# A two-layer gated cross-attention and expert kernel: an early Exp, reordered first attention bodies, and extra transposes in the second route

### What does this kernel compute?

```python
x = x + tanh(g_xattn[0]) * L0_xattn(layernorm(x), ctx, ctx, ...)   # 16 heads of 16
x = x + tanh(g_ffn[0])   * L0_ffn(layernorm(x), ...)    # 8 experts, top 2, gelu
x = x + tanh(g_xattn[1]) * L1_xattn(layernorm(x), ctx, mask, ...)
x = x + tanh(g_ffn[1])   * L1_ffn(layernorm(x), ...)    # 7 experts and a no-op one, top 2, relu

# attention
score = einsum('bhqd,bhkd->bhqk', q, k) / sqrt(16)
attn = einsum('bhqk,bhkd->bhqd', softmax(score), v)
# second router
weights = softmax(x @ router_w.T + router_b); topk_vals, topk_idx = top_k(weights, 2)
# the first 256 tokens of each expert go through it, in the order of the tokens
```

### Which lines change?

In both attentions ScalarE evaluates one Exp of one column into an unread buffer, right after it has scaled the output bias. In the first body, scores of chunks 1 and 2 are issued on TensorE ahead of the weighing of the chunk before; ScalarE takes the third Exp ahead of copying the first heads, and its key copies (`separate_keys`, `mask_keys`) stand earlier. In attention 1 four transposes of the identity follow `head_scores(1, 2)`. In the second route TensorE issues 46 transposes of the identity between the ranks and the token lists, and 48 behind the token lists.

```diff
--- before.py
+++ after.py
@@ -172,6 +172,7 @@
         bq, bk = sb("bq", [P, KC]), sb("bk", [P, KC])
         bv, bo, tgbo = sb("bv", [P, D]), sb("bo", [P, D]), sb("tgbo", [P, D])
         minus_half = sb("minus_half", [P, QT])
+        exp_unread = sb("exp_unread", [P, 1])
 
         ctx_raw = [sb(f"ctx_raw{i}", [P, KC, S]) for i in range(CB)]
         stats, mean_var = ([sb(f"{n}{i}", [P, QT, k]) for i in range(2)] for n, k in (("stats", 6), ("mean_var", 2)))
@@ -603,6 +604,7 @@
             def scale_bias():
                 act.wait_ge(wo_ld, 32)
                 act.activation(tgbo[:, :], bo[:, :], ACT.Copy, scale=tg).then_inc(tgbo_ready, 1)
+                act.activation(exp_unread[:, :], tanh_g[:, 0:1], ACT.Exp)
 
             if layer:
                 separate_keys(0)
@@ -618,13 +620,13 @@
                 mask_keys(2)
                 weight_high("wo")
                 inputs(2)
+                separate_keys(2)
                 maxima(0)
                 queries(2)
                 probabilities(0, 0)
                 probabilities(0, 1)
-                separate_keys(2)
+                probabilities(0, 2)
                 heads(0, 0)
-                probabilities(0, 2)
                 maxima(1)
                 inputs(3)
                 probabilities(0, 3)
@@ -643,16 +645,16 @@
                 weight_high("wo")
                 mask_keys(0)
                 separate_keys(1)
+                mask_keys(1)
                 inputs(2)
                 maxima(0)
                 queries(2)
                 probabilities(0, 0)
                 keys(2)
-                mask_keys(1)
                 probabilities(0, 1)
                 separate_keys(2)
+                probabilities(0, 2)
                 heads(0, 0)
-                probabilities(0, 2)
                 maxima(1)
                 inputs(3)
                 probabilities(0, 3)
@@ -1121,6 +1123,10 @@
             def fill_first(n):
                 keep_busy(pe, ps_st[:, 0, 0, 0:P], ident, n)
 
+            def fill_lin(n):
+                pe.wait_ge(q_evac, 2 * 3)
+                keep_busy(pe, ps_lin[:, 0:P], ident, n)
+
             def fill_last(n):
                 keep_busy(pe, ps_max[1][:, 0, 0:P], ident, n)
 
@@ -1179,16 +1185,18 @@
             head_scores(1, 1)
             scores(0, 0)
             head_scores(1, 2)
+            if layer:
+                fill_lin(4)
             keys(2)
             head_scores(1, 3)
+            scores(0, 1)
+            head_scores(1, 4)
             weigh_values(0, 0)
-            head_scores(1, 4)
-            scores(0, 1)
             head_scores(1, 5)
             values(2)
+            scores(0, 2)
             head_scores(1, 6)
             weigh_values(0, 1)
-            scores(0, 2)
             head_scores(1, 7)
             turn_heads(0, 0)
             x_transpose(3)
@@ -1517,6 +1525,9 @@
         def fill(n):
             keep_busy(pe, ps_rank[:, :, :].rearrange("p t e -> p (t e)"), ident, n)
 
+        def fill_rows(n):
+            keep_busy(pe, tiles["later_banks"][1][:, 0, 0:P], ident, n)
+
         def project_later(first, n):
             for u in range(first, first + n):
                 wait(pe, later_kept, u - KV_EARLY + 1 - len(tiles["later_banks"]))
@@ -1538,6 +1549,8 @@
 
         if layer == 0:
             project_later(KV_EARLY + KV_FIRST, KV_RANKED)
+        else:
+            fill_rows(46)
         for i in range(2):
             pe.wait_ge(tables_ready, i + 1)
             for t in range(TT):
@@ -1547,6 +1560,8 @@
         if layer == 0:
             done = KV_EARLY + KV_FIRST + KV_RANKED
             project_later(done, KV_UNITS - done)
+        else:
+            fill_rows(48)
 
     def dve_part(dve):
         if layer:
```

### What did one profiled run look like?

How to read it: one execution, slowest core, us unless ns; L and a number is a source line. 1 busy time by engine, 2 the same in 40 slices (tenths; PEclk the granted TensorE clock), 3 DMA queues, 4 the chain that set the end, 5 groups by cost and what they waited for, 6 DMA issues and landing times. The chain is left out here.

```text
span 811.3 us, 17023 instructions
## 1 busy us (share of the span) xinstructions
PE 737.0 (91%) x6704; PEld 617.0 (76%) x6704; DVE 584.7 (72%) x1181; ACT 468.0 (58%) x714; POOL 385.2 (47%) x375
## 2 busy tenths in 40 slices
PE   6999999999899999999999957899999998279995
PEld 6666776767799999999999956556666667269994
DVE  5777777672568999898898834767777833779972
ACT  3386666655267766667667623467766661535640
POOL 6464554131054767666666345535553130273633
PEclk9999999999999999999999988879999999579998
DMA  7010000001169878888888526000000002387732
GB/s 228 21 55 25 18 29 28 27 29 54 30 231 388 280 237 262 273 254 265 272 257 259 154 33 196 27 15 28 16 15 16 15 16 78 123 301 236 202 82 26
DMA packets 47695, 103.42 MB, mean 127 GB/s; under 512 B 9952, under 2 KB 38240, under 8 KB 39936
## 3 DMA queue, kind: packets, MB, share of 16 engines
q0 software_dynamic: 16800, 65.46, 27.2%
q1 hardware_dynamic: 30816, 36.87, 13.9%
HBM read 84.22 MB, written 17.83 MB: 126 GB/s over the span
## 5 line engine op out<-in xcount | busy, mean ns | idle before, releaser
L769 DVE TENSOR_REDUCE mx_a<-ps_max_a 128x2 f32<-128x512 f32 x256 | 164.3, 684 | 46.5 <-PE ps_max_a L1048 45.4
L580 ACT ACTIVATE prob_a<-ps_st_a 128x2048 f32<-128x2048 f32 x64 | 120.2, 1878 | 39.5 <-PE ps_st_a L1067 39.2
L89 PE MATMUL ps_h_e<-xe_t_e,w_e 128*128 128x256 f32 x368 | 106.2, 288 | 11.4 <-DVE xe_t_e L2115 11.4
L91 PE MATMUL ps_h_e<-xe_t_e,w_e 128*128 128x256 f32 x368 | 103.1, 280 | 0.0
L90 PE MATMUL ps_h_e<-xe_t_e,w_e 128*128 128x256 f32 x368 | 103.0, 280 | 0.0
L1048 PE MATMUL ps_max_a<-k_r_a,q_r_a 32*128 32x512 f32 x256 | 86.7, 525 | 5.8 <-DVE mx_a L769 2.7
L91 PE MATMUL ps_y_e<-w_e,h_early 128*128 128x256 f32 x312 | 86.7, 278 | 0.0
L1880 POOL DMA_INDIRECT xe_e<-normalised_weighted,token_of x53 | 63.9, 1206 | 45.9 <-DVE token_of L1736 28.2
L89 PEld LDWEIGHTS ps_h_e<-xe_t_e,w_e 128*128 128x128 f32 x368 | 70.4, 191 | 13.6 <-DVE xe_t_e L2115 13.6
L1067 PE MATMUL ps_st_a<-q_s_a,k_s_a 32*128 32x256 f32 x1024 | 79.8, 403 | 0.2
L1912 POOL DMA_INDIRECT x<-y_e,token_of x39 | 66.2, 1698 | 27.3 <-ACT y_e L1986 14.1
(11 more groups left out here) (310 smaller groups left out, 2059.9 us busy)
## 6 DMA issues: line engine op xcount, KB each, us to landing
w_raw_w<-L_w SPq DMA_DIRECT2D x14, 1024.0 KB, 5.6
normalised_weighted<-xr SPq DMA_DIRECT2D x16, 256.0 KB, 2.2
x_sb<-x SPq DMA_DIRECT2D x8, 256.0 KB, 3.8
ctx_raw_a<-ctx_t SPq DMA_DIRECT2D x8, 256.0 KB, 4.4
x_sb<-x SPq DMA_DIRECT2D x2, 1024.0 KB, 8.3
x<-x_sb SPq DMA_DIRECT2D x8, 256.0 KB, 2.5
later_values<-x_sb SPq DMA_DIRECT2D x8, 256.0 KB
ctx_raw_a<-later_values SPq DMA_DIRECT2D x8, 256.0 KB, 3.9
```

The lines of the kernel that those rows point to most:

```text
L89: pe.matmul(out, lhs[0], rhs[0], start=start, stop=False)
L91: return pe.matmul(out, lhs[0], rhs[1], start=False, stop=stop)
L580: act.activation(prob[n % 2][:, :, :, :], ps_st[:, :, :, :], ACT.Exp, scale=HD ** -0.5).then_inc(prob_ready, 1)
L769: dve.tensor_reduce(mx[:, q, h:h + HG + 1:HG], ps_max[j][:, :, :], AX.X, ALU.max).then_inc(max_done, 1)
```

### How long did it take before?

| what | before |
|---|---|
| median of 3 timed runs | 816.24 us (814.91 to 818.44) |
| profiled execution, its time | 813.01 us |
| its span | 811.3 us |
| TensorE busy | 737.0 us, 91% |
| VectorE busy | 584.7 us, 72% |
| ScalarE busy | 468.0 us, 58% |
| mean granted clock of TensorE | 0.961 of full |
| attention 1, steady bodies (560 to 580 us) | TensorE busy 19.44 of 20 us, clock 1.00 |
| experts 1, 716 to 720 us | TensorE busy 4.00 of 4 us, clock 0.50 |
| 28 transposes of the identity from 677.76 us, at clock 1.00 | 3.22 us |
| attention 0, first body: two Exps of 1.88 us | start at 41.39 and 47.12 us |

### What was expected?

It took TensorE to bound the steady bodies of both attentions. Attention 1's 4.7, attention 0's 0.2 and the second route's 0.6 us summed to 5.5 us, of which 5.2 were taken: 811.0 us, range 808.0 to 814.5.

### Did it help?

About level: a run takes 0.37% less time than it did.

The changed kernel takes 813.31 us (median of 10 runs, 810.65 to 815.07), the kernel before 816.17 us (10 runs, 813.82 to 818.44): ratio 0.9963 with a 95% interval of 0.9946 to 0.9980, so 2.9 us faster. In the profiled executions the spans are 809.4 and 811.3 us, 1.9 us apart.

What follows compares the result with a forecast made beforehand.

Steps and rivals of the forecast that it cites:

- the 0.5% that I had given 0.70: Whole kernel: the changed kernel faster by over 0.5%, chance 0.70; within 0.5% had 0.26, slower by over 0.5% 0.04.
- the other two (0.2 and 0.6 us): Terms of the sum besides attention 1: 0.2 us from attention 0, 0.6 us from the second route's second token group.
- The first body of attention 1 saves 4.7 us: Attention 1: load off the path, second scores directly behind the first Exp, later rounds gaining too; estimate 4.7 us.
- the second Exp came 3.7 us earlier: Attention 1, first body: second Exp put near 524 us instead of 527.65 us, 3.7 us earlier.
- near 3 us if the clock still fell: Attention 1: the lower estimate, near 3 us instead of 4.7 us, if TensorE's clock still falls.
- What the first body saves moves everything behind it: Both attentions: steady bodies are bound by TensorE, so the first body's saving moves everything behind it.
- The table load is on the path to the second scores, 1.3 us: Attention 1: first Exp waits for a 1.28 us table load; the change takes it off the path, 1.3 us.
- Attention 0 gains 0.2 us: Attention 0: no table load before the first Exp, TensorE nearly filled by key and value projections; 0.2 us allowed.
- The second token group halves, 0.6 us: Second route: the second group of token matmuls, 1.48 us at half clock, halves at full clock; 0.6 us earlier.
- The 46 transposes did what was forecast: Second route: some 18 at half clock, the rest at full, ending near 700.8 us, ahead of the second group's inputs.
- The 48 later transposes bring nothing: Second route: they end before the gathered rows arrive; 5 us idle leaves the first expert product at half clock, no gain.

### Why was the prediction right and where it missed?

Forecast: 811.0 us, 5.2 us faster, in a range of 808.0 to 814.5. Measured: 813.31 us against 816.17, 2.9 us faster (ratio 0.9963, 0.9946 to 0.9980). Direction and range held; the gain was overestimated by nearly a factor of two, and it is under the 0.5% that I had given 0.70. The range held in part by its width, for it took in every gain from 1.7 to 8.2 us: of the terms of the sum, attention 1 was too large and the other two (0.2 and 0.6 us) brought nothing.

**Main cause of the gain: the new order of the first body of attention 1, in which a chunk's scores are issued ahead of the weighing of the chunk before.** Every kernel with it is faster than the one before, the third of these only just: the whole change 0.9963, the attentions' parts without the route's transposes 0.9964, the order with four transposes but no early Exp 0.9982 (0.9964 to 0.9999), and without the four transposes 0.9953 (0.9936 to 0.9970). Without the order nothing is: the route's transposes alone 1.0005, the early Exp alone 1.0006, and the old order with its idle filled by 14 transposes 0.9989, each with an interval that holds 1. In the trace of the changed kernel the second scores directly behind the first Exp bring the second Exp from 9.1 to 5.4 us behind the first scores. Of these 3.7 us, 1.4 us are order and 2.3 us clock, for in two traces of the old order whose clock held up to there it stands at 6.8 us. Over the whole body the order is worth 1.35 us at full clock: 16.17 us in the new order and 17.52 us in the old one with its idle filled.

The timed runs agree with that size: compared at the same mean granted clock, three kernels with the new order lie 1.5 to 2.4 us below the kernel before, and the old order with its idle filled only 0.2 to 0.4 us (estimates from a line fitted to 92 runs, in which 0.01 of clock goes with 2.9 us). The rest of the gain goes with less time at half clock. In the traces attention 1 was at half clock for 6.8 us in all four kernels of the new order, for 6.8, 13.7, 13.7 and 20.5 us in those of the old one, and 6.8 us of it cost 1.8 to 2.0 us. That the new order itself brings this part is not shown: in the timed runs the new order with four transposes but no early Exp had a mean clock of 0.956, against 0.955 before. Nor were the parts of the order tried one by one (TensorE's scores, ScalarE's third Exp ahead of the head copy, the earlier key copies).

Step by step:

- *The first body of attention 1 saves 4.7 us.* Its trace saved more, 5.55 us (21.72 to 16.17), and the second Exp came 3.7 us earlier, as forecast. The mistake was to take the one trace's low clock (0.61 in 520 to 530 us) as a fixed cost of the old order. The same code took 18.44 us in another trace, with 3.4 us at half clock instead of 13.7. This is the mis-sized term: with the attentions' parts alone the kernel was 0.36% faster, 2.9 us (0.9964, 0.9949 to 0.9980), where the sum had 4.7 us for attention 1. The other figure that I gave for attention 1, near 3 us if the clock still fell, was met in size only, for in the first body the clock held.
- *What the first body saves moves everything behind it.* It held: at 6.8 us of half clock each, a body shorter by 1.35 us stands as 1.3 to 1.8 us at the end of attention 1 (165.04 us from the first scores in the old order, 163.21 to 163.70 in the new one). But in the changed kernel's trace 2.28 us came back there, as the clock fell to 0.50 at 561 to 568 us, and 1.29 us ahead of the first scores, where it fell at 496 to 500 us. Neither is bound to the change: with the route's transposes left out and all else the same, the second fall stood at 600 and 621 us and the first was absent (29.32 us to the first scores, 29.37 before); and the old order with the early Exp alone had the first (at 496 to 500 us).
- *The table load is on the path to the second scores, 1.3 us, and behind it come only the weighing and the scores.* Wrong: the path left out a wait. In the old order the weighing behind the first Exp stands behind a pair of head scores that waits for VectorE's statistics and reduction (TensorE released at 521.92 us, the pair done at 523.30, the Exp at 522.67). With only the load moved the body went from 21.72 to 21.67 us and the ratio was 1.0006; in the new order the body took 16.28 us with the load in its place and 16.17 with it moved. The medians of these last two kernels, 812.77 and 811.13 us, leave room for more, but their intervals overlap. The Trainium skill, "ScalarE activation tables: per-element evaluation and per-set limits", section "What a function is on this engine", puts a change between table sets at one load of 1283 ns; the trace agrees, with 1.28 us.
- *Attention 0 gains 0.2 us.* It gained nothing in the trace, and was not timed by itself: its first body, scores to scores, went from 17.87 to 17.98 us. Its second Exp came 1.8 us earlier (45.34 instead of 47.12 us), but TensorE is filled there, and the turning of the heads now waits for the third Exp (head copy at 52.16 us, 50.81 before).
- *The second token group halves, 0.6 us.* Wrong. The 46 transposes did what was forecast: they took 6.38 us, ended as the first group started, and put the clock at 1.00. But 16 matmuls took 1.49 us at 1.00 and 1.48 us at 0.50. The step that failed is that the clock sets their time. Their weights are a column of a table of 16 columns, so neighbours lie 32 bytes apart, and one takes some 90 ns; 16 rank matmuls just before, at 0.50, with bf16 weights of the same shape in one piece and 8 moving columns instead of 39, took 0.57 us. That the stride is what sets it was not tried, and type and columns differ too. The Trainium skill, "SBUF — State Buffer", section "Door 1: The DMA port swizzle", says that each access that crosses to another line of 16 bytes pays a penalty; the two durations, 1.48 and 0.57 us, are in line with that.
- *The 48 later transposes bring nothing.* Right: the first expert product ran at 0.50 from 713.98 to 718 us, as before from 715.71 to 720 us. TensorE idles for 5.1 us ahead of it, and the clock fell within this idle, at 711.2 us.

### What carries over to other kernels?

Before a fall of TensorE's clock seen in one trace is put into a sum, look at a second trace of the same code: here one execution's 13.7 us at half clock were 3.4 us in another, and falls appeared in bodies that nobody had touched. Where timed runs come with a mean clock, compare them at the same clock as well; but a clock raised where the engine only fills a wait buys nothing (0.965 instead of 0.956 here, at a ratio of 1.0005). Compare long stretches, such as first scores to the end of the attention, together with their time at half clock; they agreed within 0.5 us for the four kernels of the new order while their first bodies differed by 2 us. Before an idle engine or a load is priced, follow the instruction it releases and see which other wait ends last, and before filling a gap for the clock's sake, see whether the instructions behind it run faster at the higher clock at all.

### What did the runs show of the hardware?

- TensorE's clock falls in stretches where it is nearly always busy. From 560 to 570 us it was busy for 9.86 of 10 us and had 0.66 granted; the kernel before had 1.00 there at 9.51 us busy, and 1.00 at 9.64 us busy from 564 to 574 us, where the same instructions stand. Just ahead of this fall stand eight matmuls of 8 columns, four transposes and a pair of head scores of 32 rows; they stand in the kernel before as well, without a fall behind them. All eight traces had falls behind the first scores of attention 1, at places from 522 to 633 us. The Trainium skill, "TensorE: Matmul & The Clock Gate", section "What's actually happening", says that the monitor of activity runs freely and doesn't start with the kernel, so that the same kernel switches at other points from run to run; the traces are in line with that, with 13.7 and 3.4 us at half clock in the same code. What causes these falls is not shown.
- Matmuls with 128 columns of f16 weights at a stride of 32 bytes took 1.44 to 1.49 us for 16, at 1.2 GHz (1.46 to 1.48 us) and at 2.4 GHz (1.44 to 1.49 us) alike.
